# Loading edge records and edge rows two chunks at a time, storing edge weights in pairs of chunks, and reading bucket numbers mid-group, in a fused graph-network kernel

## The chip, the core and the metric

The program runs on one core of one Trainium2 chip: TensorE (PE), VectorE (DVE), ScalarE (ACT), GpSimd (POOL), SyncE (SP) and 16 DMA engines beside them. The metric is the time of one execution on the device, in microseconds. Everything is computed in float32.

## What is computed

The reference chains two pairs of layers over 6250 nodes of 256 features and 200,000 edges. The parts that the change touches are the two sums over edges:

```python
# layer 0: gated graph update
feat_in  = h @ W_in + b_in
feat_out = h @ W_out + b_out
a_in  = segment_sum(feat_in[src] * iw[:, None], dst)
a_out = segment_sum(feat_out[dst] * ow[:, None], src)
...
# layer 1: messages, with weights made for each edge by a small network
r = silu(silu(silu(edge_rbf @ M1) @ M2) @ M3)
tpw = (r @ M4).reshape(-1, 4, C)
...
m0e = tpw[:, 0] * x0 * sh0[:, None] + tpw[:, 3] * einsum('ecx,ex->ec', x1, sh1) * inv3
```

`x0` and `x1` are projected node features gathered by the sending node; the messages are summed by the receiving node. Between and after these stand a mixture of eight experts, a node-wise mixing of the messages, and a feed-forward layer on a selected half of the nodes.

## The kernel before

Edges lie sorted by receiving node (`dst`). Nodes are cut into 49 buckets of 128, and the edges of a bucket are padded, in the numbering of the chunks only, to a multiple of 256. A chunk is 128 edges, one to a partition; there are 1664 (`CHUNKS`). Chunks come in pairs that belong to one bucket, and four chunks make a quad. The table `K.tab` holds, for each chunk, its first edge (row "off") and its bucket (rows "dst" and "src"). Where a chunk reaches beyond its bucket, the rows that it loads belong to the next one, and the match against the bucket's nodes drops them.

The program is a chain of stages, each with its own block; inside a block every engine runs its own program, and the order among engines comes from semaphores alone.

*The spreading loop*, in `expand_stage`. For each of 416 quads: SP loads the quad's records (8 words to an edge: nodes, weights, place) from `records` into one of eight buffers `rec` (L811 to L817: for each chunk it reads the offset from the table with `value_load`, L815, and issues one DMA of 128 rows of 32 B, L817). DVE's `prepare` waits for them (L910) and builds the match matrices `which` (L916). PE transposes these (`turn_which`, L1092), ACT copies them out of PSUM (L989), and PE multiplies them with a bucket's rows of `fo` (`spread_pair`, L1103), for which it reads the two bucket numbers of the quad from the table (`buckets`, called at L1112, the read itself at L1151). ACT scales and evacuates (L1000), and POOL scatters each chunk's 128 rows of 1056 B to `sent_rows` (L838). The loads run up to eight quads ahead: SP waits until the quad eight back has been spread.

In the same loop `EdgeMlp` makes the weights of the edges, eight edges of each of 125 partitions to a group, one group to two quads, 200 groups. PE: `pe_attr` (L447), `pe_layer1` (L453), `pe_layer23` (L460), `pe_weigh` (L468, in four parts p). DVE evacuates each part of `pe_weigh` into one of four buffers `out` (`dve_evacuate`, L544). ACT applies silu (L500, L507), copies eight small columns into `out` (`act_note`, L485), loads new edge rows every fourth group (`act_load`, L476) and stores the finished group to `edge_w`, one DMA of 125 rows of 8448 B (`act_store`, L491), at the end of the second quad of the next group. Semaphore `stored` keeps a buffer of `out` from being written before its store four groups ago is done.

*The pair stage* gathers on POOL (L1216) and sums both directions of layer 0.

*The message stage*, in `message_stage`. For each quad SP loads four times 128 rows of `edge_w`, 1056 B each, again by an offset read from the table (L1688 to L1691), into one of eight buffers `row`; POOL gathers node rows (L1705); ACT and DVE form the products; PE sums them by bucket (L1803) and DVE adds them up (L1749).

## Time and profile before

| | us |
|---|---|
| median of 3 runs (11262.58 to 11295.62) | 11278.98 |
| the profiled execution | 11340.59 |
| its span, first to last instruction | 11339.0 |

| engine | busy, us | share of the span |
|---|---|---|
| PE | 7633.9 | 67% |
| DVE | 6129.8 | 54% |
| POOL | 5171.2 | 46% |
| ACT | 3142.9 | 28% |

The shares are means over stages with different limits. The preparation takes about the first 989 us, the spreading loop runs to about 4115, the pair stage to 6270, the update, the experts and a projection to 7810, the message stage to 10245, and the rest to the end. In rows of the DMA view a queue's share is the time that its packets took as a part of what 16 engines had: q0 carries POOL's transfers, q1 those that SP issues, q10 those that ACT issues. Where a wait names another engine's line, that line's end is what ended the wait by semaphore.

### The profile page before, as it was taken

Reading aid. Unit: us, or ns where it says so; the run is one execution under the profiler, and the core shown is the slowest. Engines: PE = TensorE matmul, PEld = TensorE weight load, DVE = VectorE, ACT = ScalarE, POOL = GpSimd, SP = SyncE. Lnnn points to the kernel's source line nnn. Section 1 sums busy time; section 2 is a strip of 40 time slices with the busy share of each in tenths; the row PEclk is TensorE's granted clock in tenths of the full one; section 3 lists DMA queues with packets and bytes.
Section 4 is the critical chain, followed back from the end, with each engine's and each line's share of the span. In section 5 each row is a group of like instructions: output and inputs, shape, how many; then the busy total and the mean of one; then the engine's idle time right before and its main releaser. Section 6 shows DMA issues by size and latency. Waiting matters only on the chain. (4 is left out here: it accounts for less than half of the span.)

```text
span 11339.0 us, 159115 instructions
## 1 busy us (share of the span) xinstructions
PE 7633.9 (67%) x30911; PEld 5404.9 (48%) x30912; DVE 6129.8 (54%) x15408; ACT 3142.9 (28%) x9318; POOL 5171.2 (46%) x5011
## 2 busy tenths in 40 slices
PE   0255777777777757777777568996777676663284
PEld 0123444444444446555565336663555555553153
DVE  3795333333333446666666233335888888875413
ACT  0002444444444410000000122222555555541021
POOL 0002455455555567777777100003777777770000
PEclk9567888888888879999999888998999999997597
DMA  5102444444444456666666521005666666663212
GB/s 195 53 34 99 148 155 146 149 153 150 152 155 152 155 172 206 202 201 206 206 204 203 144 74 51 29 23 164 183 190 185 184 184 183 183 175 102 92 47 81
DMA packets 1005529, 1635.29 MB, mean 144 GB/s; under 512 B 360431, under 2 KB 769505, under 8 KB 953049
## 3 DMA queue, kind: packets, MB, share of 16 engines
q0 software_dynamic: 241296, 667.87, 20.0%
q1 hardware_dynamic: 697565, 700.80, 19.8%
q10 hardware_dynamic: 66448, 264.59, 6.2%
q14 instruction: 191, 1.56, 0.0%
q8 instruction: 29, 0.48, 0.0%
HBM read 1057.41 MB, written 604.08 MB: 147 GB/s over the span
## 5 line engine op out<-in xcount | busy, mean ns | idle before, releaser
L1705 POOL DMA_INDIRECT msg_got<-up,msg_index x1664 | 1884.7, 1133 | 2041.8 <-DVE msg_index L1717 1543.1
L838 POOL DMA_INDIRECT sent_rows<-exp_second_half x1664 | 1615.1, 971 | 2458.6 <-ACT exp_second_half L1000 1999.2
L1216 POOL DMA_INDIRECT pair_got<-feat_in,pair_index x1664 | 1661.7, 999 | 552.7 <-issue 451.9
L1803 PE MATMUL psum<-msg_first,msg_same 128*128 128x256 f32 x3328 | 1113.9, 419 | 767.6 <-DVE msg_second L1742 734.7
L1784 ACT ACTIVATE msg_xsh<-msg_got,msg_row 128x64 f32<-128x64 f32 x4992 | 1236.8, 334 | 1221.4 <-DMA msg_got<-up,msg_index 1204.0
L1292 PE MATMUL psum<-pair_got,pair_pick_in 128*128 128x256 f32 x3328 | 893.6, 415 | 556.8 <-DMA pair_got<-feat_in,pair_index 556.4
L1803 PEld LDWEIGHTS psum<-msg_first,msg_same 128*128 128x128 f32 x3328 | 647.8, 205 | 1016.8 <-DVE msg_acc L1749 857.7
L544 DVE TENSOR_TENSOR exp_first_half<-psum,exp_second_half 125x512 f32<-125x512 f32 x800 | 553.5, 692 | 982.3 <-PE psum L468 980.1
L1803 PE MATMUL psum<-msg_second,msg_same 128*128 128x256 f32 x3328 | 1062.8, 403 | 0.0
L1292 PEld LDWEIGHTS psum<-pair_got,pair_pick_in 128*128 128x128 f32 x3328 | 652.6, 204 | 771.9 <-DMA pair_got<-feat_in,pair_index 685.5
L468 PE MATMUL psum<-exp_second_half,exp_first_half 64*125 64x256 f32 x3200 | 616.8, 465 | 573.8 <-DVE exp_first_half L544 573.7
L1103 PE MATMUL psum<-exp_fo,exp_second_half 128*128 x3328 | 956.6, 414 | 0.1
L1283 PE MATMUL psum<-pair_sent,pair_pick_out 128*128 128x256 f32 x3328 | 812.3, 388 | 75.5 <-DVE pair_pick_out L1241 75.5
L1000 ACT ACTIVATE exp_second_half<-psum,exp_second_half 128x256 f32<-128x256 f32 x1664 | 698.8, 471 | 431.2 <-PE psum L1103 427.2
L1103 PEld LDWEIGHTS psum<-exp_fo,exp_second_half 128*128 128x128 f32 x3328 | 636.5, 207 | 221.8 <-issue 164.2
L1283 PEld LDWEIGHTS psum<-pair_sent,pair_pick_out 128*128 128x128 f32 x3328 | 655.0, 197 | 174.4 <-DVE pair_pick_out L1241 71.4
L1803 PEld LDWEIGHTS psum<-msg_second,msg_same 128*128 128x128 f32 x3328 | 682.8, 205 | 108.6
L468 PEld LDWEIGHTS psum<-exp_second_half,exp_first_half 64*125 64x125 f32 x3200 | 260.0, 199 | 904.8 <-DVE exp_first_half L544 574.5
L1385 ACT ACT_TABLE_LOAD x7 | 9.0, 1283 | 2294.8 <-DVEq L1396 2294.0
L1249 DVE TENSOR_TENSOR pair_acc_in<-pair_acc_in,psum 128x256 f32 x832 | 348.9, 419 | 392.6 <-PE psum L1292 364.9
L910 DVE TENSOR_TENSOR exp_second_half<-exp_second_half,base 128x4 f32 (+1 forms) x416 | 65.2, 157 | 880.7 <-DMA exp_second_half<-records 762.1
L1249 DVE TENSOR_TENSOR pair_acc_out<-pair_acc_out,psum 128x256 f32 x832 | 347.7, 418 | 340.8 <-issue 323.8
(376 smaller groups left out, 11821.4 us busy)
## 6 DMA issues: line engine op xcount, KB each, us to landing
pair_sent<-sent_rows SPq DMA_DIRECT2D x208, 1056.0 KB
msg_row<-edge_w SPq DMA_DIRECT2D x1664, 132.0 KB
edge_w<-exp_first_half ACTq DMA_DIRECT2D x200, 1031.2 KB
sent_rows<-exp_zero SPq DMA_DIRECT2D x101, 264.0 KB, 4.7
exp_second_half<-records SPq DMA_DIRECT2D x1664, 4.0 KB
sent_rows<-exp_second_half POOLq DMA_INDIRECT x1664
pair_got<-feat_in,pair_index POOLq DMA_INDIRECT x1664
msg_got<-up,msg_index POOLq DMA_INDIRECT x1664
```

Of the source, the lines that this page charges most:

```text
L468: ins = self.nc.tensor.matmul(self.weight_part[0:EP, n, :], self.hid3[k % 2][C * n:C * n + C, p * EP:(p + 1) * EP], self.m4[C * n:C * n + ...
L544: self.nc.vector.tensor_tensor(self.out[k % self.OUT][:, 2 * p:2 * p + 2, 0:DIM].rearrange("p n (a d) -> p n a d", d=C), self.weight_part[ ...
L838: nc.gpsimd.indirect_dma_start(out=sent_rows[:, :], out_offset=bass.IndirectOffsetOnAxis(ap=place_i[:, h % RECS, c:c + 1], axis=0), in_=ou ...
L1000: nc.scalar.activation(out_row[:, h % RING, c, 0:DIM], K.ps[2 + p][:, m * DIM:(m + 1) * DIM], ACT.Copy, scale=rec[:, h % RECS, c, R_OW:R_O ...
L1103: ins = nc.tensor.matmul(K.ps[2 + p][:, m * DIM:(m + 1) * DIM], whichT[:, h % 2, c * P:(c + 1) * P], fo[:, where[p], :], start=True, stop= ...
L1216: nc.gpsimd.indirect_dma_start(out=got[:, QUAD * h + c, :], out_offset=None, in_=feat_in[:, :], in_offset=bass.IndirectOffsetOnAxis(ap=ind ...
L1249: TT(acc[:, where[p], :], acc[:, where[p], :], K.ps[bank][:, 0:DIM], ALU.add).then_inc(added, 1)
L1283: ins = nc.tensor.matmul(K.ps[4 + (2 * h + p) % 4][:, 0:DIM], pick_out[:, h % 2, c, :], sent[:, h // 2, h % 2 * QUAD + c, 0:DIM], start=(m ...
L1292: ins = nc.tensor.matmul(K.ps[(2 * h + p) % 4][:, 0:DIM], pick_in[:, h % 2, c, :], got[:, QUAD * h + c, :], start=(m == 0), stop=(m == 1))
L1705: nc.gpsimd.indirect_dma_start(out=got[:, QUAD * h + c, :], out_offset=None, in_=table[:, :], in_offset=bass.IndirectOffsetOnAxis(ap=index ...
L1784: ins = nc.scalar.activation(xsh[:, h % 2, c, a, :], got[:, QUAD * h + c, C * (a + 1):C * (a + 2)], ACT.Copy, scale=row[:, h, c, DIM + SH1 ...
L1803: ins = nc.tensor.matmul(K.ps[(2 * h + p) % 8][:, 0:DIM], same[:, h % 2, c, :], terms.rearrange("p k d -> p (k d)"), start=(n == 0 and k = ...
```

## The change

It does four things.

1. In the spreading loop SP reads the two offsets of a quad's chunk pairs with one table read (the new `offsets`) and loads two chunks with one DMA: 256 rows of `records`, two neighbouring rows to a partition, 64 B for each. Its loop goes over the eight buffers of `rec` rather than over 16 quads, and a `hold` (a nop) stands after its wait. The zeroed rows behind `records` and `edge_w` grow from 128 to 256.
2. In the message stage the same for `edge_w`: two DMAs of 128 x 2112 B to a quad.
3. `act_store` stores two of a group's eight chunks' worth at a time, 125 rows of 2112 B, as soon as that part is evacuated: parts 0 and 1 at the end of the group's own second quad, parts 2 and 3 in the first quad of the next, where `act_note` now stands as well.
4. PE reads the bucket numbers of the next quad in the middle of this one, before the second `spread_pair`.

```diff
-    def act_store(self, act, g, k):
-        act.wait_ge(self.evacuated, g * 4 + 4)
+    def act_store(self, act, g, k, p):
+        act.wait_ge(self.evacuated, g * 4 + p + 1)
         act.wait_ge(self.noted, g + 1)
-        act.dma_start(self.table[:, bass.ds(g * self.GROUP, self.GROUP), :],
-                      self.out[k % self.OUT]).then_inc(self.stored[k % self.OUT], 16)
+        act.dma_start(self.table[:, bass.ds(g * self.GROUP + 2 * p, 2), :],
+                      self.out[k % self.OUT][:, 2 * p:2 * p + 2, :]).then_inc(self.stored[k % self.OUT], 16)
...
-            def turn(i):
-                for h in range(QUADS):
-                    if not (isinstance(i, int) and i == 0 and h < RECS):
-                        sp.wait_ge(spread_out, (i * QUADS + h - RECS + 1) * QUAD)
-                    for c in range(QUAD):
-                        off = sp.value_load(K.tab[K.row["off"]:K.row["off"] + 1, bass.ds(i * SLOTS + QUAD * h + c, 1)],
-                                            min_val=0, max_val=EDGES)
-                        sp.dma_start(rec[:, h % RECS, c, :], records[bass.ds(off, P), :]).then_inc(rec_loaded[h % RECS], 16)
-
-            laps(sp, turn)
+            def turn(i, first=False):
+                for h in range(RECS):
+                    n = i * RECS + h
+                    if not first:
+                        sp.wait_ge(spread_out, (n - RECS + 1) * QUAD)
+                        hold(sp)
+                    for p, off in enumerate(offsets(nc, sp, K, n * QUAD)):
+                        sp.dma_start(rec[:, h, 2 * p:2 * p + 2, :],
+                                     records[bass.ds(off, PAIR), :].rearrange("(p c) w -> p c w", c=2)).then_inc(rec_loaded[h], 16)
+
+            turn(0, first=True)
+            with sp.Fori(1, CHUNKS // (RECS * QUAD)) as i:
+                turn(i)
...
                     if h % 2 == 0:
                         if more(i, k, 2):
                             mlp.act_silu1(act, g + 2)
+                        if not (isinstance(i, int) and i == 0 and k == 0) and more(i, k, -1):
+                            for p in range(2, 4):
+                                mlp.act_store(act, g - 1, (k - 1) % 8, p)
+                        if more(i, k, 0):
+                            mlp.act_note(act, i, k)
...
                     else:
-                        if more(i, k, 0):
-                            mlp.act_note(act, i, k)
                         if more(i, k, 3):
                             mlp.act_attr(act, g + 3)
-                        if not (isinstance(i, int) and i == 0 and k == 0) and more(i, k, -1):
-                            mlp.act_store(act, g - 1, (k - 1) % 8)
+                        if more(i, k, 0):
+                            for p in range(2):
+                                mlp.act_store(act, g, k, p)
...
-                    where = buckets(nc, pe, K, "dst", i * SLOTS + QUAD * h)
+                    if h == 0:
+                        where = buckets(nc, pe, K, "dst", i * SLOTS)
...
+                        following = buckets(nc, pe, K, "dst", i * SLOTS + QUAD * h + QUAD)
                         spread_pair(i, h, 1, where)
+                        where = following
...
+def offsets(nc, eng, K, at):
+
+    row = K.row["off"]
+    return nc.values_load_multi_w_load_instructions(
+        K.tab[row:row + 1, bass.ds(at, 2, 2)], engines=[eng.engine], min_val=0, max_val=EDGES,
+        skip_runtime_bounds_check_because="the offsets are clipped to the number of edges where they are made")[1]
...
-                    for c in range(QUAD):
-                        at = sp.value_load(K.tab[K.row["off"]:K.row["off"] + 1, bass.ds(i * SLOTS + QUAD * h + c, 1)],
-                                           min_val=0, max_val=EDGES)
-                        sp.dma_start(row[:, h, c, :], edge_w[bass.ds(at, P), :]).then_inc(loaded[h], 16)
+                        hold(sp)
+                    for p, at in enumerate(offsets(nc, sp, K, i * SLOTS + QUAD * h)):
+                        sp.dma_start(row[:, h, 2 * p:2 * p + 2, :],
+                                     edge_w[bass.ds(at, PAIR), :].rearrange("(p c) w -> p c w", c=2)).then_inc(loaded[h], 16)
```

How instructions stand on three engines. SP, the load of one chunk's records and the start of the next, before (a DMA's width is in words for each of 128 partitions; `exp_second_half` is the buffer that holds `rec`):

```order
L815 TENSOR_LOAD tab
L815 ISA x2
L817 ISA
L817 DMA exp_second_half<-records 128x8
L815 TENSOR_LOAD tab
```

SP after, one whole quad:

```order
L1165 TENSOR_LOAD tab
L817 ISA
L817 DMA exp_second_half<-records 128x16
L817 ISA
L817 DMA exp_second_half<-records 128x16
```

Before, the first four rows stand four times to a quad; now one table read stands ahead of two loads, and that is the quad.

ACT, in the lap that is written out, the end of a group's second quad and the quad after it, before (L989 copies the match matrices, L1000 evacuates spread rows, L507 and L500 are silu; `exp_first_half` holds `out`):

```order
L485 ACTIVATE exp_first_half<-exp_second_half 125x8x8
L496 ACTIVATE exp_first_half<-psum 128x125
L491 DMA edge_w<-exp_first_half 125x2112
L989 ACTIVATE exp_second_half<-psum 128x512
L996 ACTIVATE exp_second_half<-exp_second_half 128x4
L1000 ACTIVATE exp_second_half<-psum,exp_second_half 128x256 x2
L507 ACTIVATE exp_first_half<-psum 128x500
L1000 ACTIVATE exp_second_half<-psum,exp_second_half 128x256 x2
L500 ACTIVATE exp_first_half<-psum 128x500
```

ACT at the same place after (L993 is L989 of before, L1000 and L1004 are its L996 and L1000):

```order
L496 ACTIVATE exp_first_half<-psum 128x125
L491 DMA edge_w<-exp_first_half 125x528 x2
L993 ACTIVATE exp_second_half<-psum 128x512
L1000 ACTIVATE exp_second_half<-exp_second_half 128x4
L1004 ACTIVATE exp_second_half<-psum,exp_second_half 128x256 x2
L507 ACTIVATE exp_first_half<-psum 128x500
L1004 ACTIVATE exp_second_half<-psum,exp_second_half 128x256 x2
L500 ACTIVATE exp_first_half<-psum 128x500
L491 DMA edge_w<-exp_first_half 125x528 x2
L485 ACTIVATE exp_first_half<-exp_second_half 125x8x8
```

One store of a whole group, a group late, became two stores at the end of each quad, and the small copy L485 moved to the first quad.

PE, one quad and the start of the next, before (L1092 transposes the match matrices, L1103 spreads, L460, L453 and L468 are the edge network):

```order
L1151 TENSOR_LOAD tab
L1092 MATMUL psum<-ident,exp_second_half 128x128 x4
L1103 ISA
L1103 MATMUL psum<-exp_fo,exp_second_half 128x256 x2
L460 MATMUL psum<-exp_first_half,exp_second_half 128x500
L468 MATMUL psum<-exp_second_half,exp_first_half 125x256 x2
L1103 ISA
L1103 MATMUL psum<-exp_fo,exp_second_half 128x256 x2
L453 MATMUL psum<-exp_first_half,exp_second_half 128x125 x4
L468 MATMUL psum<-exp_second_half,exp_first_half 125x256 x2
```

PE after (L1100 and L1111 are L1092 and L1103 of before):

```order
L1100 MATMUL psum<-ident,exp_second_half 128x128 x4
L1111 ISA
L1111 MATMUL psum<-exp_fo,exp_second_half 128x256 x2
L460 MATMUL psum<-exp_first_half,exp_second_half 128x500
L468 MATMUL psum<-exp_second_half,exp_first_half 125x256 x2
L1173 TENSOR_LOAD tab
L1111 ISA
L1111 MATMUL psum<-exp_fo,exp_second_half 128x256 x2
L453 MATMUL psum<-exp_first_half,exp_second_half 128x125 x4
L468 MATMUL psum<-exp_second_half,exp_first_half 125x256 x2
```

The table read moved from ahead of the transposes to behind the first part of L468 (in the other quad of a group, behind L460).

## Rows read from the trace of the kernel before

**Rows 1.** Stretches: length, busy (x count) by engine, PE clock, DMA share, GB/s
```profile
1035.00:4001.00 2966.00, 2237.87 (x10497) 1425.27 (x10495) 1133.16 (x4263) 1353.12 (x3373) 1543.91 (x1592) 0.88 0.47 152
4115.00:6270.00 2155.00, 1591.88 (x6560) 1284.66 (x6560) 1382.44 (x4100) 0.00 (x0) 1637.59 (x1640) 0.95 0.61 201
7810.00:10245.00 2435.00, 1676.96 (x6612) 1321.08 (x6610) 2002.83 (x4135) 1228.02 (x4956) 1884.66 (x1664) 0.93 0.66 183
```
**Rows 2.** Groups by line, POOL, 8000 to 10000: busy, mean ns, idle before and releasers
```profile
L1705 POOL DMA_INDIRECT msg_got<-up,msg_index x1386 | 1578.6, 1139 | 422.5 <-issue 417.0 <-DVE msg_index L1717 5.5
```
**Rows 3.** Waits, 1035 to 4001: total us, times, longest us
```profile
POOL sent_rows L838 <- ACT exp_second_half L1000: 981.1, 264, 16.0
...
DVE exp_second_half L910 <- DMA exp_second_half<-records: 719.5, 86, 16.3
...
PE psum L468 <- DVE exp_first_half L544: 573.7, 93, 14.6
...
PEld psum L1092 <- issue: 293.2, 391, 2.6
```
**Rows 4.** Timeline of SP's issues, 2486 to 2494: start, us, what, count
```profile
2486.26 9.30 SPq L817 DMA_DIRECT2D exp_second_half<-records  x2
```
**Rows 5.** Line L817 on SP: ns min/median/max, first and last start
```profile
L817 SPq DMA_DIRECT2D exp_second_half<-records x1664: 294/333/8303, 989.1 to 4050.7; - x185
```
**Rows 6.** DMA queues, 1645 to 1648: packets, MB, share of 16 engines
```profile
q10 hardware_dynamic: 46, 0.39, 30.7%
```
**Rows 7.** DMA queues, 2487 to 2492
```profile
q0 software_dynamic: 162, 0.45, 30.4%
q10 hardware_dynamic: 60, 0.47, 23.4%
q1 hardware_dynamic: 59, 0.00, 0.7%
```
**Rows 8.** Line L491 on ACT: ns min/median/max, first and last start
```profile
L491 ACTq DMA_DIRECT2D edge_w<-exp_first_half x200: 268/269/297, 1034.6 to 4000.9; - x100
```
**Rows 9.** DMA queue and issues (KB each, us to landing), 375 to 445
```profile
DMA packets 5760, 10.82 MB, mean 155 GB/s; under 512 B 640, under 2 KB 640, under 8 KB 5760
...
q1 hardware_dynamic: 5760, 10.82, 39.3%
...
sent_rows<-exp_zero SPq DMA_DIRECT2D x40, 264.0 KB, 2.0
```
**Rows 10.** DMA queues, 1035 to 4001
```profile
q0 software_dynamic: 76416, 215.29, 23.0%
q10 hardware_dynamic: 31980, 228.20, 19.9%
q1 hardware_dynamic: 228240, 6.59, 4.1%
```
**Rows 11.** DMA queues, 2468 to 2490
```profile
q0 software_dynamic: 739, 2.06, 29.5%
q10 hardware_dynamic: 286, 2.12, 23.7%
q1 hardware_dynamic: 1533, 0.04, 3.8%
```
**Rows 12.** DMA queues, 2516 to 2524
```profile
q0 software_dynamic: 242, 0.70, 34.4%
q10 hardware_dynamic: 89, 0.75, 26.0%
q1 hardware_dynamic: 383, 0.01, 2.6%
```
**Rows 13.** DMA issues of the whole execution: count, KB each
```profile
edge_w<-exp_first_half ACTq DMA_DIRECT2D x200, 1031.2 KB
...
exp_first_half<-rows_dst ACTq DMA_DIRECT2D x50, 375.0 KB
```
**Rows 14.** Line L1151 on PE's queue: ns min/median/max, first and last start
```profile
L1151 PEldq TENSOR_LOAD <-tab x416: 520/1104/3859, 1012.4 to 4054.2; - x139
```
**Rows 15.** Groups by line, POOL, 4500 to 6000
```profile
L1216 POOL DMA_INDIRECT pair_got<-feat_in,pair_index x1150 | 1150.3, 1000 | 350.6 <-issue 315.3 <-DVE pair_index L1228 35.4
```

More of the change, by code:

```diff
@@ L745, in expand_stage @@
         zero = s.sb("zero", [P, 2 * WROW])
-        far = s.sb("far", [P, REC])
+        far = s.sb("far", [P, 2 * REC])
         sq = s.sb("sq", [P, 2, DIM])
@@ L852, in _ @@
             nc.vector.memset(y[:, TILES - 1, :], 0.0).then_inc(x_cleared, 1)
-            link(nc.vector.memset(far[:, R_DST:R_DST + 1], FAR))
+            nc.vector.memset(far[:, R_DST:R_DST + 1], FAR)
+            link(nc.vector.memset(far[:, REC + R_DST:REC + R_DST + 1], FAR))
             dve.wait_ge(x_loaded, 64)
@@ L1038, in _ @@
             for n in range(mlp.OUT):
-                act.wait_ge(mlp.stored[n], 32 * mlp.turns)
+                act.wait_ge(mlp.stored[n], 128 * mlp.turns)
         @block.tensor
@@ L1130, in turn @@
                             mlp.pe_layer23(pe, g + 1, 1)
+                        if h + 1 < QUADS:
+                            following = buckets(nc, pe, K, "dst", i * SLOTS + QUAD * h + QUAD)
                         spread_pair(i, h, 1, where)
+                        where = following
                         if more(i, k, 3):
```

18 lines of the change are left out of this document (9 added, 9 removed).

## The prediction

> **What bounds the kernel now.** I read the stages first. The loop that spreads features to edges lasts 2966 us from its first store to its last, the message stage 2435 us [rows 1]; the diff touches these two and nothing else of weight. Next, who is never idle. In the message stage it is GpSimd: in a stretch of 2000 us its gathers are busy 1578.6 us and their issue takes 417.0 us, 1996 together, and the waits for their indices come to 5.5 us [rows 2]. That stage goes at the pace of GpSimd. In the spreading loop no engine is full; PE is busy 2238 of 2966 us, so there I read the waits. VectorE waits 719.5 us, in 86 pieces of up to 16.3 us, for the load of records; PE waits 574 us for VectorE's L544 in 93 pieces of up to 14.6 us, GpSimd 981 us for ScalarE [rows 3]. It is one stall, handed on: records come late, VectorE stands still, and the others stand still behind it.
>
> Why are they late? They are small (4 KB) and are asked for eight quads (groups of four chunks) ahead. But SyncE itself is held: at 2486.26 two issues take 9.30 us [rows 4], where one issue's median is 0.33 us [rows 5]. Its queue is full, because the DMA engines don't take its packets. The DMA rows tell which engines. In a stretch with the edge-weight store nearly alone, its queue (q10) uses 30.7% of 16 engines, 4.9 of them: a store runs on five engines only, 46 packets of 8448 B in 3 us, 320 ns each [rows 6]. And while SyncE is held, q1 (records) and q10 get the same number of packets through, 59 and 60 in 5 us [rows 7]: one for one, however large the store's are. A records load is 128 packets and 16 four-byte ones, nine on each engine. On the five engines one packet in turn then takes 5 us x 5 / 59 = 0.42 us, a load 3.8 us, the four loads of a quad 15.3 us. Quads pass every 7.45 us on average (199 intervals of stores, 1034.6 to 4000.9 us, two quads each) [rows 8]. So a store's backlog eats the lookahead, then the loop waits until it has drained.
>
> **The change part by part.** *Store in four pieces.* Packets of 2112 B. The only such ones in the trace are the zero fills: 5120 packets and 640 four-byte ones use 39.3% of 16 engines for 70 us, 86 ns each [rows 9]. Four are 344 ns where one was 320: the store's work grows by 7.5%. But a record's turn shrinks by 0.234 us, to 0.19 us.
>
> *Two chunks to a records load.* 32 B become 64 B for each partition, still 128 packets, half the loads: nine turns of 0.19 us are 1.7 us, two loads a quad 3.4 us, below any pace that the loop can reach. No row shows a 64 B packet; between 9 ns (q1's 4.1% of 16 engines for 2966 us over 228240 packets [rows 10]) and the 86 ns of 2112 B, I take the near end; even the far one makes it 9 x 0.27 x 2 = 4.8 us. SyncE now reads two offsets at once and issues twice instead of four times a quad. The stall on records therefore goes: at most the 574 us for which PE waited on VectorE [rows 3], which alone would make 2392 us of the 2966, 6.0 us a quad.
>
> *What is late next: the five engines themselves.* Per engine of the five, the store's queue takes 19.9% x 16/5 = 63.7% of the loop, the scatter's 23.0%, records 4.1% [rows 10], 90.8 in sum. Where backlog is certain the same sum is over 100, since times of packets overlap: 23.7 x 3.2 + 29.5 + 3.8 = 109 over the longest stretch [rows 11], 106 in 2487 to 2492 [rows 7], 120 in 2516 to 2524 [rows 12]. Full is thus 106 to 120, and I take 109, from the longest. After the change: of q10's 19.9, 8% by bytes is row loads (50 of 375 KB beside 200 of 1031 KB [rows 13]), so 18.3 x 1.075 + 1.6 = 21.3, times 3.2 is 68.1; plus 23.0; plus half of 4.1: 93.2. Full engines do that in 93.2/109 = 85.5% of 2966 us, 2536 us or 6.4 us a quad; by 106 it is 2608, by 120 it is 2304. The gain is 430 us (358 to 662). Since this is longer than the 2392 us without stall, the DMA engines set the pace.
>
> *ScalarE issues 800 stores, not 200.* 600 x 0.27 us [rows 8] are 161 us of its queue. It is busy 1353 of 2966 us [rows 1] and issues beside queued activations, so I count nothing. If that cover failed, it would cost 161 us, and more if it is held at a full queue as SyncE is: no row shows ScalarE held (longest issue 297 ns). Behind a held store stand the copy of the next match matrices and the evacuations, and PE and GpSimd wait for those. The five engines work on while it is held, so the loss is only what they idle afterwards: between 0 and, if each held half-group adds its own 50 packets x 86 ns = 4.3 us for a tenth of 400 quads, 170 us. I take 30 us, near zero, since the backlog stays behind a held store.
>
> *Bucket numbers read mid-group.* PE's read takes 1104 ns in the median [rows 14]; ahead of the transposes PE's weight loads stand 293 us for "issue" [rows 3]. Moved behind queued matmuls it may give back 0 to 293 us of PE time, or cost nothing. Below the DMA pace it buys nothing: 0.
>
> *Message stage.* Loads are halved there too, but GpSimd sets the pace: 0. The end above is this: its gathers take 1139 ns here and 1000 in the pair stage [rows 2, 15], and if the edge rows' packets made the difference, 1664 x 0.13 = 220 us could return; the other end is 0, for no wait is added. VectorE is fuller here as well (2003 of 2435 us against 1382 of 2155 [rows 1]), which explains it as well, so I take 0. The larger zero rows and one more memset before the loop are one-time work of a microsecond or two.
>
> **Sum.** -430 + 30 = -400 us. The profiled execution took 11340.6 us (span 11339.0); the runs' median is 11278.98, 0.5% lower, and a saving of 400 us scales to 398 by that. Forecast 11279 - 400 = 10,880 us (in a profile 10,940).
>
> A rule speaks against the store's pieces. In the zero fills forty DMAs of 264 KB, each 2.0 us from issue to landing, go out within 70 us, 1.75 us apart [rows 9], and no engine stands still for a landing. The Trainium skill, "DMA: Bandwidth & Descriptors", section "Anatomy of one DMA", puts a fixed cost of about 2 us on each DMA and advises coalescing; by it, if it held the engines, 600 more would add 1200 us. By the row it doesn't hold them.
>
> **The rivals.** *Held ScalarE* (partial gain): the store's descriptors fill its queue, the loop regains only part: 6.7 to 7.2 us a quad, 100 to 300 us saved, 10,980 to 11,180 us. For: the five engines will be full. Against: they don't idle while it is held.
> *More than the DMA sum*: full is 120, not 109, and the earlier bucket numbers let PE use it: 5.8 us a quad, 660 us saved, 10,620 us. For: [rows 12]. Against: that stretch is 8 us long.
> *Message stage gains too*: 220 us more, 10,660 us. For: slower gathers. Against: VectorE's share.
> *Slower*: ScalarE held at the store's issue in every half-group, with nothing beside it. The five engines need 4.3 us for its 50 packets; it turns into a loss from the point at which more than 1.05 us (7.45 less 6.4) per quad is exposed. With half of it exposed, 2.1 us x 398 - 400 = +436: 11,715 us. Against: the issue comes a quad after the last, and the engines have been working since.
> *Landings in series*: 600 stores x 2.0 us of landing [rows 9] on engines that wait for each: +1200 - 400, 12,080 us. The spacing in the row denies it. The fixed cost that the Trainium skill states ("DMA: Bandwidth & Descriptors", "Anatomy of one DMA") would do this if it held the engines.
> *No effect*: late records are a symptom of full engines and the store's extra 7.5% eats the rest: 11,280 us.
>
> **How the numbers follow.** Forecast 0.58; held ScalarE 0.20; beyond the DMA sum 0.07; message stage 0.06; slower 0.04; landings in series 0.01; no effect 0.04. What a measurement here can tell from no change is 0.3%, 34 us. Faster: 0.91; same: 0.04; slower: 0.05. The range takes in the whole of the DMA bounds (358 to 662 us, less 30), with that the message stage's case, and most of the held one: 10,650 to 11,130 us.
>
> **What would show it.** In the changed profile: VectorE's wait for records in the loop near zero (right) or still hundreds of us (wrong); the longest records issue under 1 us; stores 12.8 us apart (2 x 6.4), not 14.9; q10, q0 and q1 summing, as above, near 109 over the whole loop. Issues of stores by ScalarE that take some us now and then, in sum under 200 us, fit; over 400 us are the held case. PE's issue time ahead of the transposes goes down. The message stage stays within 40 us of 2435, its gathers near 1.13 us; if they fall to 1.0, the packets were their cause. The forecast is wrong if the loop's DMA sum stays near 91 while the records' wait is gone: then something other than DMA sets the pace.

## The result, and the profile after

| | median, us | lowest to highest | ratio to before, 95% interval |
|---|---|---|---|
| before | 11287.3 | 11262.58 to 11314.6 (4 runs) | |
| after | 10977.15 | 10969.36 to 11013.07 (4 runs) | 0.9723 [0.969, 0.9757] |

The change makes the kernel faster by 310 us, where 400 were forecast. The profiled execution of after took 11013.07 us, its span is 11011.5 us.

The stretches of after, in the columns of [rows 1]: the spreading loop, the pair stage, the message stage.

```profile
1030.00:3734.00 2704.00, 2241.33 (x10529) 1387.28 (x10527) 1121.54 (x4294) 1231.55 (x3376) 1557.54 (x1594) 0.93 0.54 167
3855.00:6010.00 2155.00, 1596.38 (x6552) 1288.13 (x6552) 1379.06 (x4100) 0.00 (x0) 1638.79 (x1635) 0.95 0.61 201
7545.00:9920.00 2375.00, 1664.87 (x6622) 1311.65 (x6621) 2009.85 (x4145) 1232.29 (x4974) 1826.54 (x1664) 0.94 0.62 188
```

The pair stage has not moved. The message stage's stretch is 60 us shorter; its ends are rounded, so the stage is dated by its issues as well, the first issue of edge rows (below, 7821.1 before and 7558.8 in after) and the store of its sums, before and after:

```profile
L1695 SPq DMA_DIRECT2D msg<-msg_acc x1: 406/406/406, 10267.6 to 10267.6; - x1
```
```profile
L1717 SPq DMA_DIRECT2D msg<-msg_acc x1: 400/400/400, 9934.9 to 9934.9; - x1
```

That is 2376 us instead of 2447, 70 less. The loop is dated by its stores: lines L491 (ScalarE's issues of stores) and L817 (SyncE's of records) in after, ns minimum/median/maximum, then first and last start, as in [rows 5, 8].

```profile
L491 ACTq DMA_DIRECT2D edge_w<-exp_first_half x800: 268/1618/7666, 1023.4 to 3734.4; - x160
L817 SPq DMA_DIRECT2D exp_second_half<-records x832: 332/333/2714, 988.0 to 3759.0; - x167
```

From 1023.4 to 3734.4 are 2711 us (6.8 us a quad), 255 less than the 2966 of before; it begins 11 us earlier. Its end thus comes 266 us earlier. With the message stage's 70 that is 336, where the two spans differ by 327.5; the parts between and behind are some 9 us longer. SyncE is held far less than before: its longest issue is 2.7 us, where it was 8.3 [rows 5]. ScalarE is held instead: the median of its issues is 1.6 us, the longest 7.7, where 0.297 was the longest before [rows 8]. Added up over the trace, the 800 issues take 1462 us.

Waits in the loop of after, 1030 to 3734, as in [rows 3]:

```profile
DVE exp_first_half L544 <- PE psum L468: 1542.7, 664, 10.7
POOL sent_rows L841 <- ACT exp_second_half L1004: 747.1, 341, 9.5
PEld psum L1111 <- issue: 674.7, 709, 8.0
ACT exp_second_half L993 <- issue: 628.0, 166, 11.4
...
ACT exp_first_half L485 <- issue: 360.2, 105, 7.5
...
PEld psum L1100 <- issue: 150.7, 394, 2.2
```

The row of VectorE and the records, 719.5 us before, is no longer among them; asked for by its line (L914) over the whole execution it is this, in us and times:

```profile
  DMA exp_second_half<-records: 7.1, 1
```

New are two rows of ScalarE, 628 and 360 us of "issue" ahead of the copy of the match matrices (L993) and of the small copy (L485). The timeline of ScalarE in after shows what they are (start, length, what, and in brackets the idle time before it):

```profile
2488.00 4.08 ACTq L491 DMA_DIRECT2D edge_w<-exp_first_half  x1
2488.08 0.59 ACT L507 ACTIVATE exp_first_half<-psum 128x500 f32<-128x500 f32 x1
...
2489.26 0.31 ACT L496 ACTIVATE exp_first_half<-psum 128x125 f32<-128x125 f32 x1
2492.18 0.60 ACT L993 ACTIVATE exp_second_half<-psum 128x512 f32<-128x512 f32 x1 [2.61 <-issue]
```

One store's issue lasts 4.08 us. What was queued ahead of it ends by 2489.6; then ScalarE stands still, and the next quad's copy starts just as the issue returns. PE and GpSimd wait behind that copy. The DMA queues in 1030 to 3734, as in [rows 10]:

```profile
q0 software_dynamic: 76549, 215.67, 26.8%
q10 hardware_dynamic: 109513, 228.05, 24.2%
q1 hardware_dynamic: 114987, 6.59, 2.9%
```

On the five engines that the store uses, 24.2 x 3.2 + 26.8 + 2.9 = 107.1%: the sum that the prediction called full (106 to 120), now over the whole loop. It is a sum of the times that packets were in flight, and these overlap.

### The profile page after: what moved, and what is told of

The parts are those of the page before. It is cut to its first block and busy times, and to the rows that moved or that the text cites. A ratio compares the mean times of both kernels' runs of the same rounds, so it can differ in the third digit from the quotient of the medians.

```text
span 11011.5 us, 146402 instructions
## 1 busy us (share of the span) xinstructions
PE 7624.7 (69%) x30911; PEld 5356.4 (49%) x30912; DVE 6111.9 (56%) x15409; ACT 3016.7 (27%) x9318; POOL 5128.1 (47%) x5011
## 5 line engine op out<-in xcount | busy, mean ns | idle before, releaser
L1727 POOL DMA_INDIRECT msg_got<-up,msg_index x1664 | 1826.5, 1098 | 2034.8 <-DVE msg_index L1739 1539.9
L1111 PE MATMUL psum<-exp_fo,exp_second_half 128*128 x3328 | 973.3, 419 | 463.0 <-ACT exp_second_half L1004 412.0
L1111 PEld LDWEIGHTS psum<-exp_fo,exp_second_half 128*128 128x128 f32 x3328 | 623.1, 204 | 762.6 <-issue 706.2
L1004 ACT ACTIVATE exp_second_half<-psum,exp_second_half 128x256 f32<-128x256 f32 x1664 | 699.3, 480 | 112.1 <-PE psum L1111 109.8
L468 PE MATMUL psum<-exp_second_half,exp_first_half 64*125 64x256 f32 x3200 | 588.0, 445 | 0.0
L1259 DVE TENSOR_SCALAR pair_pick_in<-count,pair_local_all,pair_iw_all 128x128 f32<-128x128 f32 x1664 | 470.4, 365 | 49.0 <-PE psum L1305 31.9
L460 PE MATMUL psum<-exp_first_half,exp_second_half 128*128 128x500 f32 x800 | 477.6, 682 | 1.4 <-ACT exp_first_half L500 0.7
```

Source lines behind the costliest of these rows:

```text
L468: ins = self.nc.tensor.matmul(self.weight_part[0:EP, n, :], self.hid3[k % 2][C * n:C * n + C, p * EP:(p + 1) * EP], self.m4[C * n:C * n + ...
L1004: nc.scalar.activation(out_row[:, h % RING, c, 0:DIM], K.ps[2 + p][:, m * DIM:(m + 1) * DIM], ACT.Copy, scale=rec[:, h % RECS, c, R_OW:R_O ...
L1111: ins = nc.tensor.matmul(K.ps[2 + p][:, m * DIM:(m + 1) * DIM], whichT[:, h % 2, c * P:(c + 1) * P], fo[:, where[p], :], start=True, stop= ...
L1727: nc.gpsimd.indirect_dma_start(out=got[:, QUAD * h + c, :], out_offset=None, in_=table[:, :], in_offset=bass.IndirectOffsetOnAxis(ap=index ...
```

## The experiments

Two questions were open: what of the change brought the gain and what took some of it away; and what makes the message stage shorter. Each ratio is to the kernel before on the same chip.

**One part of the change at a time**

*Pairs only*: the kernel before with the paired loads of records and edge rows; store and bucket numbers as before. *Store only* has the four pieces alone, *buckets only* the mid-group table read alone. Store only moves the small copy (`act_note`) as the change does. Of each the core, against before, with lines left out at the dots:

```diff
-                    for c in range(QUAD):
-                        off = sp.value_load(K.tab[K.row["off"]:K.row["off"] + 1, bass.ds(i * SLOTS + QUAD * h + c, 1)],
-                                            min_val=0, max_val=EDGES)
-                        sp.dma_start(rec[:, h % RECS, c, :], records[bass.ds(off, P), :]).then_inc(rec_loaded[h % RECS], 16)
+                    for p, off in enumerate(offsets(nc, sp, K, n * QUAD)):
+                        sp.dma_start(rec[:, h, 2 * p:2 * p + 2, :],
+                                     records[bass.ds(off, PAIR), :].rearrange("(p c) w -> p c w", c=2)).then_inc(rec_loaded[h], 16)
```
```diff
-                        if not (isinstance(i, int) and i == 0 and k == 0) and more(i, k, -1):
-                            mlp.act_store(act, g - 1, (k - 1) % 8)
+                        if more(i, k, 0):
+                            for p in range(2):
+                                mlp.act_store(act, g, k, p)
```
```diff
-                    where = buckets(nc, pe, K, "dst", i * SLOTS + QUAD * h)
+                    if h == 0:
+                        where = buckets(nc, pe, K, "dst", i * SLOTS)
...
+                        following = buckets(nc, pe, K, "dst", i * SLOTS + QUAD * h + QUAD)
                         spread_pair(i, h, 1, where)
+                        where = following
```

> Records and edge rows in pairs as in the changed kernel; the store is one DMA per group and the bucket numbers are read at the quad's head, as before. Loop from first to last store: 2966 us before, 2711 changed. Theory 'full engines' (the five DMA engines of the store set the pace): packets of 8448 B cost them less than four of 2112 B, so the work is 63.7% + 23.0% + half of 4.1% of 2966 us, 2630 us, at a sum of 107 a loop of about 2460 us, and 10,710 us in all with 60 us less in the message stage. Theory 'records turn' (a record still waits for a whole 8448 B packet): 18 turns of 0.42 us are 7.6 us a quad while a store's backlog lasts, so waits for records stay, 100 to 400 us, loop 2600 to 2850 us, 10,850 to 11,110 us. Theory 'held ScalarE' (the held issue of the split store is what costs): ScalarE isn't held here, loop near 2400 us if records come in time.

> The store in four pieces as in the changed kernel; records and edge rows one chunk at a time and bucket numbers at the head, as before. 'Full engines': the wait for records goes already by the shorter turn (36 turns of 0.2 us are 7.2 us a quad, about the pace), DMA sum near 107, loop 2711 to 2800 us, ScalarE held about 1200 us, 11,030 to 11,130 us in all (no gain in the message stage). 'Records turn': waits for records of 100 us and more remain and the loop is above 2800 us. 'Held ScalarE': as full engines, it doesn't tell these two apart.

> Only the bucket numbers are read mid-group. All theories: the pace is set by late records, so 0 to 60 us less than before, 11,230 to 11,290 us. If PE's read at the head of a quad is on the path, 100 to 290 us less.

| | median, us | ratio | loop by its stores, us | VectorE's wait for records, us |
|---|---|---|---|---|
| pairs only | 10803.9 | 0.9569 [0.9542, 0.9595] | 2496 | 310.7 |
| store only | 11227.79 | 0.9952 [0.9931, 0.9973] | 2848 | 312.6 |
| buckets only | 11240.34 | 0.996 [0.9945, 0.9975] | 2868 | 494.2 |

The paired loads alone give 490 us, more than the whole change; the pieces 67, the buckets 55 (by the medians). Pairs only lies between its first two theories: loop and time are 36 and 94 us above the first one's, while the wait for records is in the second one's range. Store only came out as its second theory had it, with 313 us of waits for records and a loop above 2800 us; buckets only is in its first range. Stores and DMA queues (1033 to 3529) with pairs only:

```profile
L491 ACTq DMA_DIRECT2D edge_w<-exp_first_half x200: 268/269/292, 1033.2 to 3529.2; - x100
```
```profile
q0 software_dynamic: 76249, 214.83, 27.3%
q10 hardware_dynamic: 31956, 228.04, 23.6%
q1 hardware_dynamic: 114192, 6.55, 3.0%
```

Here 23.6 x 3.2 + 27.3 + 3.0 = 105.8: the five engines are as full as in after, and yet the loop is 215 us shorter. ScalarE is never held. VectorE still waits 311 us for records. So the records' stall is not what the time of after hangs on, and the split of the store, good by itself, is a loss beside the pairs.

**Undoing the split alone, and splitting in two**

*Split undone* is the kernel after with its store put back, and the small copy with it:

```diff
-                        if more(i, k, 0):
-                            for p in range(2):
-                                mlp.act_store(act, g, k, p)
+                        if not (isinstance(i, int) and i == 0 and k == 0) and more(i, k, -1):
+                            mlp.act_store(act, g - 1, (k - 1) % 8)
```

> The kernel after with the store alone undone: one store of a whole group, 125 rows of 8448 B on five DMA engines, at its old place, and the small copy back beside it; pairs and mid-group bucket numbers stay. Theory A (the store's pieces cost more of the five engines' time than the prediction's 7.5%; everything else of the change gains): the loop takes 2430 to 2500 us against 2711, the whole 10,740 to 10,810 us, the engines' sum again near 106 and ScalarE's issues at 0.27 us. Theory B (the mid-group bucket numbers are what the kernel after lost against pairs alone): the loop stays above 2650 us, the whole above 10,930 us.

*Halves* keeps the places and stores 4224 B of a row in one DMA:

```diff
-        act.dma_start(self.table[:, bass.ds(g * self.GROUP + 2 * p, 2), :],
-                      self.out[k % self.OUT][:, 2 * p:2 * p + 2, :]).then_inc(self.stored[k % self.OUT], 16)
+        act.dma_start(self.table[:, bass.ds(g * self.GROUP + 2 * p, 4), :],
+                      self.out[k % self.OUT][:, 2 * p:2 * p + 4, :]).then_inc(self.stored[k % self.OUT], 16)
```

> The kernel after with the store in two halves of 125 x 4224 B, issued at the same two places as the pairs of pieces (half the issues, packets of twice the size). Theory A (the size of the packets sets what the split costs): between the whole store and the quarters, nearer to the whole one, loop 2520 to 2620 us, the whole 10,800 to 10,900 us. Theory B (the size of the packets is nothing; that the store comes earlier, or that ScalarE is held, costs): loop 2660 to 2730 us, the whole 10,930 to 11,010 us.

Both ran beside the kernel after, unchanged:

> The kernel after, unchanged, beside the others on the same chip: 10,950 to 11,010 us by either theory; the message stage from its first edge-row issue to its last 2310 to 2335 us if the 92 us by which this was shorter than before belong to the kernel, 2370 us or more if they were chance of one profile.

| | median, us | ratio | loop, us |
|---|---|---|---|
| split undone | 10787.11 | 0.9554 [0.9532, 0.9576] | 2481 |
| halves | 11029.47 | 0.9776 [0.9753, 0.98] | 2745 |
| after once more | 10989.9 | 0.9735 [0.9712, 0.9757] | 2729 |

Issues of stores with the split undone, then with halves:

```profile
L491 ACTq DMA_DIRECT2D edge_w<-exp_first_half x200: 268/269/293, 1033.1 to 3513.8; - x100
```
```profile
L491 ACTq DMA_DIRECT2D edge_w<-exp_first_half x400: 268/2491/12506, 1023.7 to 3768.8; - x134
```

The split costs 203 us, beside the same pairs and buckets; the first theory of that run holds. But the size of the packets is not what sets this price, as the first theory of halves had it: with packets of twice the size and half the issues halves are no better than quarters (15 us above the range even of their second theory in the loop, 19 us in the whole), and ScalarE is held longer at each issue. The queues of halves in 1024 to 3769:

```profile
q0 software_dynamic: 76596, 215.80, 29.0%
q10 hardware_dynamic: 57729, 227.70, 23.6%
q1 hardware_dynamic: 114887, 6.59, 2.8%
```

The five engines are again full, 23.6 x 3.2 + 29.0 + 2.8 = 107.3. Averaged over the packet records of the loop, a group's row of 8448 B takes 344 ns in one packet (split undone), 2 x 193 = 386 in two (halves) and 4 x 97.6 = 390 in four (after); GpSimd's scatter packets of 4224 B, which the change does not touch, take 209, 245 and 222 ns. The median store packet takes 319, 2 x 164 and 4 x 89 ns. By medians halving the packet costs 3%, by means 12%.

**The store issued by SyncE**

In the kernel after, SyncE issues the four pieces after a quad's record loads, not ScalarE:

```diff
+                    if h % 2 and (not isinstance(g, int) or 0 <= g < mlp.groups):
+                        sp.wait_ge(mlp.evacuated, g * 4 + 4)
+                        hold(sp)
+                        sp.wait_ge(mlp.noted, g + 1)
+                        hold(sp)
+                        n = (h - 7) // 2 % mlp.OUT
+                        for p in range(4):
+                            sp.dma_start(mlp.table[:, bass.ds(g * mlp.GROUP + 2 * p, 2), :],
+                                         mlp.out[n][:, 2 * p:2 * p + 2, :]).then_inc(mlp.stored[n], 16)
```

> The kernel after, with the four 125x2112-B pieces of a group issued by SyncE (once in two quads, after that quad's record loads, two quads and a half behind the group's own) instead of by ScalarE; still on five DMA engines. Theory A (a held ScalarE costs what the kernel after lost against pairs alone, 173 us): ScalarE isn't held any more, the loop falls from 2711 us to about 2500, the whole to 10,750 to 10,850 us. Theory B (the five engines are full, and 2112-B packets take 12% more of their time than whole ones; the held ScalarE is only where the queue shows): the loop stays at 2650 to 2750 us, the whole at 10,930 to 11,030 us, with records' loads now held behind the stores on SyncE and VectorE waiting for them by some hundred us.

It took 11188.68 us, 0.9915 [0.9886, 0.9944], with a loop of 2892 us: slower than either theory expected. SyncE's issues of stores, then VectorE's wait for records (1024 to 3916):

```profile
L827 SPq DMA_DIRECT2D edge_w<-exp_first_half x800: 262/695/6904, 1024.3 to 3916.0; - x160
```
```profile
DVE exp_second_half L927 <- DMA exp_second_half<-records: 449.1, 79, 12.3
```

ScalarE is free, but now the record loads stand behind the held stores, and the old stall is back. This run doesn't price a held ScalarE by itself, since it exchanges one hold for another. It shows that the hold comes along with the store when SyncE issues it. The queues in 1024 to 3916:

```profile
q0 software_dynamic: 76975, 216.88, 29.2%
q1 hardware_dynamic: 218134, 216.87, 24.6%
q10 hardware_dynamic: 6110, 18.05, 1.6%
```

By the packet records 2.7 of q1's 24.6% are records, the rest is the store; so the five engines' sum is (24.6 - 2.7 + 1.6) x 3.2 + 29.2 + 2.7 = 107.1 here too, in a loop 181 us longer than that of after, with the same bytes. A scatter packet takes 259 ns here and a piece of the store 101.6. So a sum near 107 says that these engines are full, but not how much they get done: it stands at 105 in a loop of 2481 us (23.4 x 3.2 + 27.3 + 3.1, split undone) and at 107 in one of 2892.

**The store on all engines**

The store of 125 partitions is issued as 112 and 13, here with the pieces of after (*pieces on 16*):

```diff
-        act.dma_start(self.table[:, bass.ds(g * self.GROUP + 2 * p, 2), :],
-                      self.out[k % self.OUT][:, 2 * p:2 * p + 2, :]).then_inc(self.stored[k % self.OUT], 16)
+        for here in (slice(0, 112), slice(112, EP)):
+            act.dma_start(self.table[here, bass.ds(g * self.GROUP + 2 * p, 2), :],
+                          self.out[k % self.OUT][here, 2 * p:2 * p + 2, :]).then_inc(self.stored[k % self.OUT], 16)
```

> The changed kernel, but each piece of the store goes as 112 and 13 partitions, so that all 16 engines carry it. 'Full engines': the store's work per engine falls to about a third, nothing in DMA is full any more, ScalarE is not held, and the loop goes at PE's pace, 2250 to 2450 us, 10,520 to 10,720 us in all. 'Held ScalarE': the same loop, since the queue empties faster. If neither the engines nor the held issues but the order of work on ScalarE or PE sets 6.8 us a quad, the loop stays near 2700 us and the time near 10,980 us.

*Whole on 16* is split undone with the same two slices; *16 alone* is the kernel before with the two slices and nothing else:

```diff
-        act.dma_start(self.table[:, bass.ds(g * self.GROUP, self.GROUP), :],
-                      self.out[k % self.OUT]).then_inc(self.stored[k % self.OUT], 16)
+        for here in (slice(0, 112), slice(112, EP)):
+            act.dma_start(self.table[here, bass.ds(g * self.GROUP, self.GROUP), :],
+                          self.out[k % self.OUT][here]).then_inc(self.stored[k % self.OUT], 16)
```

> The kernel after, with the store as in the run of the store spread alone: one whole group at its old place, as two DMAs of 112 and 13 partitions (400 issues on ScalarE, not 800 or 1600). Theory A (with all 16 engines PE's own work sets the pace, as in the run with pieces on 16 engines, 5.13 us a quad): loop 2000 to 2100 us, the whole 10,300 to 10,400 us. Theory B (pieces are worth something by themselves once the engines are not full: smaller turns for the records): slower than with pieces on 16 engines by over 50 us, over 10,410 us.

> The kernel before, with one edit: the store of a group goes as two DMAs, of 112 and of 13 partitions, so that it isn't bound to five DMA engines; whole rows of 8448 B, old place, records and edge rows still one chunk to a load. Theory A (the five engines that carry the store are the root, the records' stall is its symptom): VectorE's wait for records falls below 100 us, ScalarE's issues stay near 0.27 to 0.35 us, the loop takes 2050 to 2350 us, the whole 10,350 to 10,700 us (the message stage unchanged, near 2410 to 2435 us). Theory B (four single-chunk loads to a quad are too many turns by themselves, whichever engines the store uses): the wait stays over 300 us and the loop over 2600 us, the whole above 10,900 us.

| | median, us | ratio | loop, us |
|---|---|---|---|
| pieces on 16 | 10359.43 | 0.9183 [0.9157, 0.9209] | 2051 |
| whole on 16 | 10414.89 | 0.9222 [0.919, 0.9254] | 2098 |
| 16 alone | 10741.79 | 0.9513 [0.948, 0.9547] | 2378 |

Pieces on 16: issues of stores, the loop (columns of [rows 1]) and its queues.

```profile
L492 ACTq DMA_DIRECT2D edge_w<-exp_first_half x1600: 317/328/1482, 1022.1 to 3073.1; - x178
```
```profile
1022.00:3073.00 2051.00, 2041.11 (x10550) 1318.96 (x10549) 1120.98 (x4296) 1260.31 (x3385) 1558.09 (x1590) 1.00 0.70 220
```
```profile
q10 hardware_dynamic: 129073, 228.98, 35.6%
q0 software_dynamic: 76266, 214.87, 30.4%
q1 hardware_dynamic: 114973, 6.59, 3.8%
```

With twice the issues of after, ScalarE is hardly held (median 0.33 us), and no wait for records is listed. The queues spread over all engines now and sum to 69.8% of them. PE is busy 2041 of 2051 us at a granted clock of 1.00: PE's own work is the bound. The loop is 199 us shorter than even the lower end of what was expected. Whole on 16 has the loop that its first theory gave, but its time is 15 us above that theory's range and 5 us above the mark of the second. Whole or in pieces makes no difference that these runs can tell: the intervals overlap. So a cost of the pieces shows only where the five engines are full. Why five: the Trainium skill, "DMA: Bandwidth & Descriptors", section "Why a DMA increments its semaphore by 16 and not by 1", says that a DMA gets the largest number of engines up to 16 that divides the slowest dimension on both of its sides: 5 for 125, 16 for 112. The trace agrees, 4.9 engines' worth before [rows 6].

16 alone falls between its theories: the loop is 28 us and the whole 42 us above the first one's ranges, while the wait for records lies in the second one's (1036 to 3414):

```profile
DVE exp_second_half L911 <- DMA exp_second_half<-records: 375.3, 151, 7.9
```

So the loads of one chunk have a price even with the store on all engines. Spreading the store and pairing the loads each take some 490 to 560 us from before, and both together, with the buckets, 890 to 940.

**The message stage**

*Singles*: the edge rows in four DMAs of 128 x 1056 B to a quad, still by one table read. *Light*: one DMA for two chunks as in after, with one of its two rows (n is 1 from the second lap on), so it leaves half of the edge rows out.

```diff
-                        sp.dma_start(row[:, h, 2 * p:2 * p + 2, :],
-                                     edge_w[bass.ds(at, PAIR), :].rearrange("(p c) w -> p c w", c=2)).then_inc(loaded[h], 16)
+                        for c in range(2):
+                            sp.dma_start(row[:, h, 2 * p + c:2 * p + c + 1, :],
+                                         edge_w[bass.ds(at, PAIR), :].rearrange("(p c) w -> p c w", c=2)[:, c:c + 1, :]
+                                         ).then_inc(loaded[h], 16)
```
```diff
-                        sp.dma_start(row[:, h, 2 * p:2 * p + 2, :],
-                                     edge_w[bass.ds(at, PAIR), :].rearrange("(p c) w -> p c w", c=2)).then_inc(loaded[h], 16)
+                        n = 2 if isinstance(i, int) and i == 0 else 1
+                        sp.dma_start(row[:, h, 2 * p:2 * p + n, :],
+                                     edge_w[bass.ds(at, PAIR), :].rearrange("(p c) w -> p c w", c=2)[:, 0:n, :]
+                                     ).then_inc(loaded[h], 16)
```

> The kernel after, with the edge rows of the message stage in four DMAs of 128 x 1056 B to a quad again (one table read for two offsets and the two rows to a partition stay). Theory A (the number of edge-row packets or of SyncE's issues is what made the stage 60 us longer before): the stage is back at 2410 to 2440 us, GpSimd's gathers at 1.12 to 1.14 us, the whole 11,010 to 11,070 us. Theory B (it came from elsewhere, as the runs with the store pieces alone and the buckets alone suggest, whose stages are 20 to 37 us shorter than before too): the stage stays at 2360 to 2390 us, gathers at 1.09 to 1.11 us, the whole 10,960 to 11,010 us.

> The kernel after, but from the second lap of the message stage on each edge-row load brings one row of 1056 B to a partition instead of two; half of the edge rows are left out there (stale rows take their place), with as many issues and packets as in the kernel after. Theory A (the edge rows' bytes beside GpSimd's gathers are what makes them slower than the pair stage's 1000 ns): gathers 1.05 us or less, the stage 2240 us or less from first to last issue, the whole under 10,900 us. Theory B (the bytes are nothing to the gathers; VectorE's instructions beside them, or the number of the packets, are): gathers 1.08 to 1.10 us, the stage 2300 to 2330 us, the whole 10,950 to 11,000 us.

Singles took 11025.2 us, 0.9761 [0.9727, 0.9795]; light 10926.56, 0.9682 [0.9652, 0.9712], where after beside light took 10989.9. SyncE's issues of edge rows, before, in after, with singles, and light:

```profile
L1691 SPq DMA_DIRECT2D msg_row<-edge_w x1664: 331/333/5929, 7821.1 to 10234.4; - x185
```
```profile
L1712 SPq DMA_DIRECT2D msg_row<-edge_w x832: 328/333/1931, 7558.8 to 9879.8; - x167
```
```profile
L1713 SPq DMA_DIRECT2D msg_row<-edge_w x1664: 327/333/7993, 7536.1 to 9899.1; - x185
```
```profile
L1713 SPq DMA_DIRECT2D msg_row<-edge_w x832: 328/333/2700, 7540.3 to 9805.6; - x167
```

From first to last that is 2413, 2321, 2363 and 2265 us. GpSimd's gathers in after (7700 to 9700), as in [rows 2], then in like stretches of singles (7736 to 9736) and light (7740 to 9740):

```profile
L1727 POOL DMA_INDIRECT msg_got<-up,msg_index x1427 | 1565.7, 1097 | 434.9 <-issue 426.3 <-DVE msg_index L1739 8.6
```
```profile
L1729 POOL DMA_INDIRECT msg_got<-up,msg_index x1411 | 1570.6, 1113 | 430.2 <-issue 415.5 <-DVE msg_index L1741 14.6
```
```profile
L1729 POOL DMA_INDIRECT msg_got<-up,msg_index x1461 | 1554.8, 1064 | 445.2 <-issue 443.1 <-DVE msg_index L1741 2.1
```

GpSimd is full in all of them (1565.7 + 426.3 of 2000 us in after); what changes is how long a gather takes. The shorter stage is no chance of one profile: over the eight kernels with paired edge rows and full bytes it takes 2308 to 2323 us, over the four that load as before 2376 to 2413. Singles lie between, with 2363 us and 1113 ns. How much of the gain this makes depends on what it is held against. Against before, whose profile is the slowest of the four that load as before, it is about half. But in like stretches the gathers of those four take 1115 to 1139 ns, and those of the eight 1092 to 1100; singles are at the edge of the four, beside store only with 1115 ns. From the first issue to the store of the sums singles take 2409 us, the four 2412 to 2447, the eight 2363 to 2379. So half of the gain or more comes with the number of DMAs and of their packets, and what is left (one table read for two, one row beside the other) was not taken apart. The total times of singles and of after have overlapping intervals, so this rests on the stage's own length, in one profile of each kernel. Light is between its theories as well: half the bytes shorten a gather by 33 ns, not to 1000. Bytes and packets of the edge rows both matter to the gathers, and most of the distance to the pair stage's 1000 ns [rows 15] is something else.

## Why the prediction was right, and where its sizes were off

**Direction, time and range.** Faster, as forecast; 10,977 lies in 10,650 to 11,130, 97 us above the forecast. That it came so near is in part luck: parts of the sum that were missed in opposite directions follow below.

**The records' stall goes: right for this kernel, for a narrower reason.** 719.5 us became 7.1. The longest records issue was to stay under 1 us and is 2.7, within the lookahead. But pairs alone leave 311 and pieces alone 313; it takes both, or pairs with the store on all engines. Nor was 2392 us the floor of a loop without the stall: with pieces on 16 it is 2051. There PE is idle for 10 us and not 728, and busy for 2041 and not 2238: the waits that the prediction left in place went too, and the matmuls ran at a higher clock.

**What is late next are the five engines, full at 106 to 120: right.** The sum was 107.1 over the whole loop. What doesn't follow from a full sum is the pace: at sums of 105 to 107 loops took from 2481 to 2892 us.

**The term that was mis-sized is the store in pieces.** The prediction let the store's work grow by 7.5%, from 320 ns to 4 x 86. In shares times length, store and row loads took 24.2% of 2704 us where they had 19.9% of 2966: 654 against 590 us. Without the row loads (1.6% of 2966, 47 us) that is 607 against 543, 12% more. The scatter, which the sum left as it was, went from 682 to 725 us. The work of the three queues was thus 107.1% of 2704 = 2896 us, not 93.2% of 2966 = 2764. At 109, 2896 gives 2657 us instead of 2536, 121 us of the miss of 168 in this term; that full was 107.1 and not 109 gives the other 47. This is the prediction's own reckoning with measured sizes; since packets that carry the same bytes take longer in one loop than in another, what it calls work is time in flight. The 86 ns came from zero fills, in a stretch in which their queue took 39.3% of 16 engines [rows 9]; in this loop a packet meets the scatter's, and the mean is 97.6 ns. It was a price from a quiet stretch put into a full one.

**"ScalarE issues 800 stores": the step that named the wrong cover.** It counted the issue as hidden beside queued activations, at 30 us in all. The mark set for the held case was a sum of issues over 400 us; it is 1462. The forecast's time is in the range by its sign and size, but by its own marks it is the held rival that came, at 6.8 us a quad (that rival had 6.7 to 7.2) and a saving of 310 us (100 to 300). Its argument against itself ("they don't idle while it is held") can be followed in part: counted from the packet records, at least one packet of ScalarE's queue (stores and row loads) is in flight for 98.9% of the loop in after and 98.5% with the split undone, against 83.8% before. The queue doesn't run dry; it gets less through. Whether each of the five engines is always at work the records don't say, for they don't name the engine. What stays open is why a store in two or four packets is served 12% more slowly. Packet size alone does not do it, since halves cost as much as quarters. A held ScalarE is not needed for it, nor the earlier place of the store: issued by SyncE, and later, a piece took 101.6 ns. How much of the 203 us is the slower service and how much the held ScalarE was not taken apart. A hold without a full engine, or pieces issued by an engine that nobody waits for, was not tried.

**Bucket numbers: 0 forecast.** PE's wait for issue ahead of the transposes fell from 293 to 151 us, as said. Alone the edit gave 0.996 [0.9945, 0.9975], 45 us by the ratio; on top of the pairs, 0.9554 against 0.9569, it can't be told from nothing. On pairs, then, the forecast of 0 holds.

**Message stage: 0 forecast, 60 to 70 us came.** That lies outside the 40 us allowed. The bound of 220 us was named and its cause, the edge rows' packets, has a part in it: a gather took 1097 ns instead of 1139, not 1000. The reason for taking 0, a VectorE fuller here than in the pair stage, fits what is left of the distance to 1000, but does not exclude a part for the packets. This gain and the loop's shortfall (255 us saved against 430 less 30) partly cancelled in the total, which is luck.

**The rule on coalescing.** Landings in series (1200 us) did not come. Still, splitting the store cost 203 us, so the advice of the Trainium skill to coalesce many small transfers ("DMA: Bandwidth & Descriptors", section "Rules for kernel authors") pointed the right way here, for a sixth of that price. "Anatomy of one DMA", the section of the Trainium skill that the prediction names, gives the 2 us for the path of DMAs issued from GpSimd, and the store is ScalarE's. With the store on all engines 1600 issues cost nothing that can be seen.

**The step that was not taken.** The prediction found that the store runs on five engines and took this as given. The experiments show it to be the larger lever: pieces on 16 reach 10,359 us.

## What to carry to other kernels

When a queue uses fewer DMA engines than there are, compute the load of those engines, not the mean, and first ask whether the transfer's outer dimension can be cut so that it uses them all: here one cut at partition 112 took 562 us by itself. Beside full engines, cutting a transfer into more DMAs moved the queue to whoever issued them, ScalarE or SyncE, and beside paired loads the time got worse. An issuer that nobody waits for was not tried. Take a packet's price from a stretch as crowded as the one that it will run in, and don't read a pace from the sum of packet times alone.

## What the runs showed that was not expected

- ScalarE, never held at 200 issues of 1031 KB (longest 0.297 us), was held up to 7.7 us at 800 of a quarter of that and up to 12.5 us at 400 of half of it, with the same bytes.
- Long issues on SyncE need not make a kernel slow: with the split undone its issues of records in the loop add up to 1090 us, the longest 8.9 us, and VectorE still waits 395 us for records, and yet no kernel with its store on five engines was faster.

```profile
L817 SPq DMA_DIRECT2D exp_second_half<-records x832: 332/853/8863, 987.2 to 3545.7; - x167
```
```profile
DVE exp_second_half L914 <- DMA exp_second_half<-records: 395.3, 124, 4.7
```

- PE's busy time in the loop is 2238 us before and 2041 us with pieces on 16, for the same matmuls: the granted clock is 0.88 in the mean there, where PE stands idle for 728 of 2966 us [rows 1], and 1.00 (2.4 GHz throughout) here, where it is idle for 10 of 2051.
- The same scatter packet of 4224 B took 209 ns beside whole stores (split undone), 245 ns beside halves and 259 ns beside pieces issued by SyncE, all on full engines.
